# Unit 0's attention scores in four quarters between group 0's projections

### Which function is being tuned?

```python
def cross_attention(x, ctx, wq, wk, wv, wo, bo):      # first block: x = ctx = layer_norm(x)
    q = (x @ wq.T).reshape(b, n, H, DH)
    k = (ctx @ wk.T).reshape(b, m, H, DH)
    v = (ctx @ wv.T).reshape(b, m, H, DH)
    sim = jnp.einsum('bihd,bjhd->bhij', q, k) * SCALE
    attn = jax.nn.softmax(sim, axis=-1)
    out = jnp.einsum('bhij,bjhd->bihd', attn, v).reshape(b, n, H * DH)
    return out @ wo.T + bo
x = cross_attention(layer_norm(x, ln1_g, ln1_b), layer_norm(x, ln1_g, ln1_b), wq1, ...) + x
```

### What was edited?

Unit 0's scores are issued in four parts of 16 matmuls. Quarter m reads chunks 2m and 2m+1 and waits only for their copies. In step -1, quarter 0 follows chunk 3, quarter 1 follows chunk 5, and quarter 2 follows chunk 7, ahead of the transposes of group 1. Quarter 3 stands where all four stood. Other units are as before.

```diff
-            def scores(u):
+            def scores(u, quarters=range(4)):
                 v, p = divmod(u, 2)
                 a, par = attn(v), v % 2
                 if p == 0:
-                    ring_read(pe, [k for b in range(2) for k in fills(v - 1, b)])
+                    ring_read(pe, [k for b in range(2) for k in fills(v - 1, b) if not narrow(u) or k[2] // 2 in quarters])
                 if narrow(u):
                     wait(pe, shifted, u)
 
-                    for m in range(4):
+                    for m in quarters:
...
                     if s % 2 == 0:
                         for w in scored(v, s):
-                            scores(w)
+
+                            scores(w, range(4) if w else [3])
...
                             for use in q[0:2]:
                                 queries(use)
+                            if v == SELF.first - 1 and p == 1:
+                                scores(0, [1])
...
                         for use in q[3:4]:
                             queries(use)
+                        if v == SELF.first - 1:
+                            scores(0, [2 * p])
```

### What does the profiler show before the change?

How to read it: one execution, slowest core, us unless ns; L and a number is a source line. 1 busy time by engine, 2 the same in 40 slices (tenths; PEclk the granted TensorE clock), 3 DMA queues, 4 the chain that set the end, 5 groups by cost and what they waited for, 6 DMA issues and landing times.

```text
span 250.0 us, 8784 instructions; the slowest of 8 cores (249.3 to 250.0 us)
## 1 busy us (share of the span) xinstructions
PE 239.2 (96%) x3820; PEld 221.8 (89%) x3820; DVE 175.9 (70%) x366; ACT 155.5 (62%) x273; POOL 87.1 (35%) x94
## 2 busy tenths in 40 slices
PE   7899999999999899999999999998999999999991
PEld 7888999999998899999999999997998998988880
DVE  2877597487569837856774981679489477778976
ACT  3567976787577566757656784736825915924381
POOL 2148727628422640642133240215133223031342
PEclk9988888888888888888888888889999999999998
DMA  6588061052024000000000000000000000000001
GB/s 147 128 247 226 5 138 37 1 153 62 3 68 106 3 3 0 3 3 4 1 5 0 3 3 3 0 3 3 3 3 4 0 3 0 4 3 21 3 13 54
DMA packets 5768, 9.16 MB, mean 37 GB/s; under 512 B 1473, under 2 KB 3521, under 8 KB 5730
## 3 DMA queue, kind: packets, MB, share of 16 engines
q1 hardware_dynamic: 5730, 8.60, 13.3%
HBM read 8.07 MB, written 0.52 MB: 34 GB/s over the span
## 4 chain that ended last, share of the span: by engine, by line
PE 85%; DVE 11%; issue 1%; ACT 1%; POOL 0%; DVEq 0%; POOLq 0%
PE ps_ring L254 15%; PE ps_ring L256 13%; PE ps_ring L255 13%; PE ps_ring L697 10%; PE ps_ring L629 7%; PE ps_o L660 6%; PE ps_s L603 6%; PE ps_ring L563 3%; PE ps_s L618 3%; PE ps_o L680 2%; DVE ot_lo L996 2%; PE ps_o L515 2%; PE ps_ring L539 2%; DVE ssum L1096 1%; PE ps_ring L532 1%
## 5 line engine op out<-in xcount | busy, mean ns | idle before, releaser
L1208 POOL TENSOR_TENSOR prob<-prob,ssum 128x1024 f32<-128x1024 f32 (+1 forms) x24 | 38.8, 1620 | 88.1 <-DVE ssum L1098 88.1
L811 ACT ACTIVATE qk<-ps_ring 128x512 f32<-128x512 f32 (+1 forms) x66 | 39.2, 595 | 22.0 <-PE ps_ring L256 22.0
L811 ACT ACTIVATE vt<-ps_ring 128x512 f32<-128x512 f32 x48 | 27.9, 597 | 6.0 <-PE ps_ring L256 5.7
L1084 DVE TENSOR_REDUCE smax<-ps_s 128x16 f32<-128x1024 f32 (+1 forms) x24 | 25.0, 1042 | 9.2 <-PE ps_s L603 7.1
L1096 DVE TENSOR_REDUCE ssum<-prob 128x16 f32<-128x1024 f32 (+1 forms) x24 | 24.7, 1030 | 5.0 <-ACT prob L841 4.9
L841 ACT ACTIVATE prob<-prob 128x1024 f32<-128x1024 f32 (+1 forms) x24 | 21.9, 914 | 9.8 <-DVE prob L1091 9.7
L1091 DVE TENSOR_TENSOR prob<-ps_s,smax 128x1024 f32<-128x1024 f32 (+1 forms) x24 | 25.1, 1045 | 0.7
L629 PE MATMUL ps_ring<-ident,prob 128*128 128x128 f32 x160 | 24.0, 296 | 0.0
L996 DVE TENSOR_TENSOR ot_lo<-ps_o,ot_hi 128x512 fp32r<-128x512 f32 x32 | 20.5, 682 | 4.3 <-ACT ot_hi L811 4.2
L660 PEld LDWEIGHTS ps_o<-pt,vt 64*64 64x64 f32 x1024 | 18.4, 149 | 4.7 <-issue 3.6
L811 ACT ACTIVATE ot_hi<-ps_o 128x512 fp32r<-128x512 f32 x32 | 17.3, 593 | 7.6 <-PE ps_o L660 7.3
(11 more groups left out here) (147 smaller groups left out, 684.2 us busy)
## 6 DMA issues: line engine op xcount, KB each, us to landing
wo_raw<-in_wo SPq DMA_DIRECT2D x2, 512.0 KB, 6.8
raw_a<-in_wqk SPq DMA_DIRECT2D x3, 256.0 KB, 5.7
raw_a<-in_wv SPq DMA_DIRECT2D x1, 512.0 KB, 5.6
raw_b<-in_wq SPq DMA_DIRECT2D x1, 512.0 KB, 6.3
raw_a<-in_wq SPq DMA_DIRECT2D x1, 512.0 KB, 4.3
raw_b<-in_w_geglu SPq DMA_DIRECT2D x1, 512.0 KB, 3.8
raw_b<-in_wo SPq DMA_DIRECT2D x1, 512.0 KB, 6.8
kt<-in_ctx SPq DMA_DIRECT2D x1, 384.0 KB, 5.6
```

What stands on the lines that cost most here:

```text
L811: return act.activation(dst, src, ACT.Copy)
L1208: pool.tensor_tensor(p, p, ssum[:, u % 2, 0:a.heads].unsqueeze(2).to_broadcast([P, a.heads, SEQ]), ALU.mult).then_inc(prob_ready, 1)
```

### What were the times without the change?

| what | value |
|---|---|
| median of 3 runs | 252.04 us (251.89 to 253.18) |
| the profiled execution's own time | 251.79 us |
| its span, slowest core (the others 249.3 to 250.0) | 250.0 us |
| TensorE matmul busy | 239.2 us (96%) |
| VectorE busy | 175.9 us (70%) |
| ScalarE busy | 155.5 us (62%) |
| TensorE's share of the chain that ended last | 85% |
| mean granted TensorE clock, slowest core | 0.878 |

### What was expected?

TensorE was taken as the bound. Moved scores (0.98 us, somewhat less at higher clock) and breaks (0.3) end the transposes about 1.2 us later, group 1's first projection 1.0 later: 252.04 + 1.0 = 253.0 us, range 252.2 to 253.8.

### What happened to the run time?

Change in run time: +0.95%.

| what | before | changed |
|---|---|---|
| median of 6 runs | 251.96 us (251.76 to 253.18) | 254.28 us (253.76 to 254.90) |
| ratio | | 1.0095, 95% interval 1.0055 to 1.0134 |
| the profiled execution's own time | 251.79 us | 253.76 us |
| its span, slowest core | 250.0 us | 252.0 us |
| medians on a second chip | 252.02 us (11 runs, 251.78 to 252.66) | 253.75 us (8 runs, 253.65 to 254.09) |

The change made the kernel slower by 0.9%. The six times of the changed kernel lie in two bunches: three between 253.76 and 253.88 us, and three between 254.68 and 254.90; the median lies between them. Two more executions on record took 253.75 and 253.66 us, like the first bunch. In the first bunch the slowest core spans 252.0 or 252.1 us; in the second one or two cores span 252.6 to 253.1 us at a mean granted clock of 0.872 to 0.874. The profiled execution is of the first bunch.

A forecast was written before the change was run, and what follows sets the result against it.

The forecast's parts named there:

- That the loss is passed on whole: TensorE, busy all 38.9 us after the first units: any delay put in before 21 us reaches the end nearly whole.
- That the chain keeps its length: From the end of group 1's transposes to the end of its low part: 1.46 us, as before, ending near 17.1 us.
- That unit 0's softmax moves by the same amount as the low part: VectorE begins unit 0's softmax after group 1's low part, so it moves by 1.0 us too and later waits keep their distances.
- about 0.1 us each, 0.3 us in all: Added TensorE time for three more breaks that the score quarters make in the run of projections.
- the end of the transposes 1.2 us later: Group 1's transposes on TensorE, behind three quarters of unit 0's scores, end about 1.2 us later, near 15.65 us.
- The removed wait of 0.42 us: TensorE's 0.42 us wait for the last copied chunk disappears, since quarter 2 and the transposes cover it.
- the way to 251.7 us: Strongest opposing case: faster VectorE and ScalarE chain or free breaks; removed 0.42 us wait and shorter low clock give 251.7.

### Why the direction was right and the size was not

**The main cause.** The changed kernel is slower because three quarters of unit 0's scores stand ahead of the transposes of group 1's rows. Behind the transposes runs a chain that TensorE can't go past: VectorE scales them, ScalarE takes the high part, VectorE the low part, and only then can group 1's first projection start. Before, the whole set of scores ran while that chain did, and the projection started without a wait at 16.12 us. Now one quarter stands there, and TensorE idles 1.17 us. Counted from group 0's first projection, the transposes end at 16.43 - 8.20 = 8.23 us instead of 14.46 - 8.12 = 6.34, and group 1's first projection starts 1.85 us later. The span grows from 250.0 to 252.0 us. Three runs show that this order is the cause, and what the split adds. With all 64 score matmuls in one piece ahead of the transposes, so with no split, that projection started 2.07 us later than before; the kernel took 255.28 us against 252.00, and the three cores whose clock did not fall and whose last copy was not late spanned 2.0 to 2.2 us more (the rest of the 3.28 us is told below). With the same three quarters ahead, but in one piece, the projection started 1.06 us later instead of 1.85: so the order costs 1.06 us, and cutting the three quarters apart another 0.79. With 1.08 us of unused matmuls put into the gap of the changed kernel, the time did not move (253.78 against 253.75 us), so it is the chain that sets the start.

**That the loss is passed on whole** held. The prediction argued from TensorE's 38.9 of 38.9 us busy behind the stretch. Counted from group 0's first projection, the last piece of TensorE's work starts 236.96 us in, against 235.17 before: 1.79 us later, for 1.85 us lost at the start. With one, two and three quarters ahead, the first projection of group 1 starts 0.62, 1.27 and 1.85 us later, and the slowest core spans 250.5, 251.3 and 252.0 us.

**That the chain keeps its length** held: from the end of the transposes to the end of the low part it takes 17.90 - 16.43 = 1.47 us, 1.46 before. From there to the projection the forecast allowed 0.05 us (17.1 to 17.15), and it took 0.15: 0.1 us of the miss.

**That unit 0's softmax moves by the same amount as the low part** missed. The forecast had VectorE begin it after the low part, but before the change its first step waited for the scores and started at 16.33 us. Now it starts at 17.82, right behind the low part: 1.49 us later, where the low part moved by 1.98. No time was seen to hang on it, as TensorE is busy 38.9 of 38.9 us from 21.1 us on either way.

**"about 0.1 us each, 0.3 us in all"** for the breaks that the quarters make in the run of projections is the step that failed. The prediction put the end of the transposes 1.2 us later (0.98 us of moved matmuls, less at the higher clock, and 0.3 of breaks). It came 1.89 us later. To price a quarter, take the time from the projection step before it to the second instruction step behind it, less the steps that would stand there anyway. That gives 0.58 us for the first quarter (11.01 to 11.83, less two steps of 0.12), 0.66 us for the second (13.03 to 13.95, less two of 0.13) and 0.54 us for the third, behind which the transposes stand (15.28 to 15.95, less one of 0.13): 1.78 us. The other 0.11 us is projections and transposes that now fall into the stretch at 0.81 of the clock (0.13 us a step instead of 0.12, 0.48 us for the transposes instead of 0.44).

Before, 64 matmuls in one piece took 1.24 us from their start to the next projection, so a quarter's share is 0.31, and the second quarter pays 0.66 - 0.31 = 0.35 us for being on its own. The run with the same three quarters in one piece says the same: 1.08 us instead of 1.78, which is 0.35 for each of the two breaks taken away. The prediction looked only at the slow first step behind the scores (0.25 us against 0.13). It left out the late start of the first score matmul (a step after 13.03 is 13.16, but it starts at 13.26) and that 16 matmuls take 0.44 us until the next instruction starts, not 0.31. With 0.35 for 0.1 the sum would have been 0.75 us larger, 253.75 us, which is what three of the first six executions (253.76 to 253.88 us) and all eight on a second chip (253.65 to 254.09) show within 0.35 us.

The weight loads (LDWEIGHTS) show where a part of it goes. Between projections the next weights are loaded while the matmul before still runs: for the projection step at 13.95 us the load starts at 13.81. At a break it does not run ahead: for the matmuls at 13.26 and 13.70 us it starts with them.

```profile
13.26 0.36 PEld L603 LDWEIGHTS ps_s<-qk 64*64 64x64 f32 x16
13.70 0.20 PEld L254 LDWEIGHTS ps_ring<-xt_hi,w_self_lo 128*128 128x128 f32 x1
13.81 0.22 PEld L255 LDWEIGHTS ps_ring<-xt_lo,w_self_hi 128*128 128x128 f32 x1
```

The Trainium skill, page "TensorEngine Tiling (Array Packing)", section "Key Properties", says that changing the tiling mode drains TensorE. The scores run on 64x64 tiles and the projections on 128x128, so each quarter changes the mode on entry and again on exit. The trace agrees as far as it goes: no weight load runs ahead across either change, and a quarter on its own costs 0.35 us more than its share. No run changes the mode alone, so how much of the 0.35 us is the drain is not shown.

**The rest of the measured 2.3 us**, about 0.5 us, is a second term that the prediction did not have. In three of the first six executions of the changed kernel (254.68 to 254.90 us) one or two cores took about 1 us more at a lower mean clock, and the median of 254.28 us lies between these and the other three. No trace of such an execution of the changed kernel was taken. In the profiles of the kernels with three or all four quarters in one piece ahead of the transposes the slowest core shows a loss of that size (1.2 to 1.4 us) with its place: about 3.5 us at a granted clock of 0.50 (1.2 GHz) behind the wait for the low part. That this is what happened in the three executions is likely from its size, not shown. What starts it stays open: other cores with the same waits, 1.18 and 1.61 us, kept 0.81, and on a second chip no core of the changed kernel spanned over 252.3 us in eight executions.

**The removed wait of 0.42 us** went as forecast, and was worth nothing, as the start of the next projection was no longer set by TensorE's own work. So the way to 251.7 us, which the prediction named as the strongest to the other side, was not open: the breaks cost more and not less, and the chain ran no faster.

### What carries over to other kernels?

Before moving work earlier on an engine that is always busy, ask what it was covering where it stood, and what it now delays: here it covered a chain of 1.66 us, and it was moved ahead of that chain's start. Price a split by the whole detour, from the step before a piece to the second step behind it, and not by the piece's share of the work: each small piece of 64x64 matmuls between 128x128 ones cost 0.35 us here. Where TensorE waits for a chain, look at what starts the chain; work put into the wait costs nothing as long as it fits (1.08 us in a gap of 1.17). Joining small pieces into one saves breaks, but the whole piece then waits for the latest of its inputs: 0.91 and 0.75 us on two of eight cores here.

### What did the runs show of the hardware?

The granted clock differs between cores of the same die within one execution. In the profiled execution of the changed kernel core 5 is at 0.81 from 12.8 us on, and core 6 at 1.00 (2.4 GHz), so that its span is 233.9 us. Core 6 from 21.1 to 60 us:

```profile
21.10:60.00 38.90, 38.90 (x799) 36.10 (x798) 31.12 (x53) 31.96 (x58) 25.39 (x23) 1.00 0.33 87
```

In every execution on record the cores that keep 0.98 or more on average do so in pairs: 0 and 1, 2 and 3, 4 and 5, 6 and 7. As long as one core is at 0.81, the kernel's time is that core's. With one quarter ahead, two of four executions had no such core (every mean clock 0.993 or more) and took 236 us, 16 us less. That is seven times the 2.3 us studied here; whether that kernel's order of work had a part in it was not tried.
